# Two heads per key-major matmul, one turn for narrow tiles, and the maxima copy on ScalarE

### What is the reference?

```python
x = x + _layernorm(_L0_attn_ref(_layernorm(x), Wq, Wk, Wv, Wu, bu))     # x is (8, 512, 128)
x = x + _layernorm(_L0_ffn_ref(_layernorm(x), ...))                      # 8 experts, top 2
x = x + _layernorm(_L1_attn_ref(_layernorm(x), W_q, W_k, W_v, W_o))     # the second attention
x = x + _layernorm(_L1_ffn_ref(_layernorm(x), ...))                      # token mix
...
def _L1_attn_ref(X, W_q, W_k, W_v, W_o):        # 16 heads of 8, 4 key/value groups of 4 heads
    Xr = rope(X)
    Q = (Xr @ W_q.T)...; K = (Xr @ W_k.T)...; V = (Xr @ W_v.T)...
    scores = jnp.einsum('bghsd,bgtd->bghst', Q, K) / jnp.sqrt(jnp.float32(D_K))
    mask = jnp.triu(jnp.ones((s, s)), k=1) * -1e9
    attn = jax.nn.softmax(scores + mask, axis=-1)
    out = jnp.einsum('bghst,bgtd->bghsd', attn, V)
    ...
    return out @ W_o.T
```

### What does the change do?

In the second attention a half of the exponent pass takes both heads of a row group for half of the queries: one matmul of up to 2 x 256 columns into one bank, one mask matmul per piece that covers both heads, one exponent of both. Tiles 2 and 3 of the exponent pass, with 256 and 128 queries, then need one turn instead of two, and only the first half has the diagonal mask. The maximum pass does the same where a tile has 256 or 128 keys: two heads share a bank, one mask matmul per piece covers both, one reduction takes all four heads. A group has 6 turns instead of 8, and the semaphore counts follow. The list of misc items of the second attention is moved: oT0, oT1 and oT2 stand at the ends of units 6, 10 and 14 instead of the middles of 7, 11 and 15, and `v` after unit 7 instead of 15. In both attentions the copy of the transposed maxima goes from VectorE, in the unit after, to ScalarE, at the end of the unit.

```diff
 CAUSAL_MISC = {0: ("oT3", "finish"), 1: ("m1", "attend"), 3: ("xoT", "finish"), 4: ("out", "finish"),
-               5: ("m2", "attend"), 6.5: ("oT0", "attend"), 8: ("xT", "project"), 9: ("m3", "attend"),
-               10.5: ("oT1", "attend"), 11: ("q", "project"), 12: ("k", "project"), 13: ("m0", "prepare"),
-               14.5: ("oT2", "attend"), 15: ("v", "prepare")}
+               5: ("m2", "attend"), 6: ("oT0", "attend"), 7: ("v", "prepare"), 8: ("xT", "project"),
+               9: ("m3", "attend"), 10: ("oT1", "attend"), 11: ("q", "project"), 12: ("k", "project"),
+               13: ("m0", "prepare"), 14: ("oT2", "attend")}
...
+            TURNS_BEFORE = (0, 2, 4, 5) if causal else (0, 2, 4, 6)
+            GROUP_TURNS = 6 if causal else 8
+            HALF = T // 2
+            def narrow(t):
+                return causal and t >= NT // 2
+            def turns_of(t):
+                return range(1 if narrow(t) else 2)
+            def turn(b, u, half=0):
+                g, t = divmod(u, NT)
+                return (b * NG + g) * GROUP_TURNS + TURNS_BEFORE[t] + half
+            def span(t, half):
+                first = q0(t) + half * HALF
+                return first, min(first + HALF, T)
...
-                    pe.wait_ge(S["p_ready"], (b * UNITS + u + 1) * HG)
+                    pe.wait_ge(S["p_ready"], 2 * turn(b, u + 1))
                     if t == 0 and (b, g) != (0, 0):
                         pe.wait_ge(S["ot_ready"], b * NG + g)
                     for j in range(HG):
...
                 def score_t(b, u, half, j):
                     g, t = divmod(u, NT)
-                    h = g * HG + half * 2 + j
                     if half == 0 and j == 1 and t == 0:
                         pe.wait_ge(m_loaded[g], (b + 1) * 16 * M_DMAS)
                     if (b, u, half) != (0, 0, 0):
-                        pe.wait_ge(S["p_ready"], (b * UNITS + u) * HG + half * 2 - j)
-                    r = rows_of(h % 2, 0, ROWS)
-                    return pe.matmul(ONE_B[j][:, q0(t):T],
-                                     KO[r, b % 2, keys_at(h), t * 128:(t + 1) * 128], QO[r, b % 2, h // 2, q0(t):T],
-                                     start=True, stop=not causal)
-                def mask_t(u, half, j, piece):
-                    g, t = divmod(u, NT)
+                        pe.wait_ge(S["p_ready"], 2 * turn(b, u, half) - j)
+                    r = rows_of(j, 0, ROWS)
+                    tile = slice(t * 128, (t + 1) * 128)
+                    if causal:
+                        first, last = span(t, half)
+                        return pe.matmul(ONE_B[j][:, 0:2 * (last - first)], KO[r, b % 2, g, tile],
+                                         QO[r, b % 2, g * HG // 2:(g + 1) * HG // 2, first:last],
+                                         start=True, stop=half == 1)
+                    h = g * HG + half * 2 + j
+                    return pe.matmul(ONE_B[j][:, :], KO[r, b % 2, keys_at(h), tile], QO[r, b % 2, h // 2, :],
+                                     start=True, stop=True)
+                def mask_t(u, j, piece):
+                    t = u % NT
                     r = rows_of(j, 0, TILE_ROWS)
                     at = piece * TILE_ROWS
-                    first = q0(t) + at
-                    return pe.matmul(ONE_B[j][:, first:first + TILE_ROWS], CAUSAL[r, 1, piece, :],
-                                     CAUSAL[r, 0, piece, at:at + TILE_ROWS], start=False, stop=piece == 1)
-                def score(b, u, j):
+                    first, last = span(t, 0)
+                    dst = ONE_B[j][:, 0:2 * (last - first)].rearrange("p (k n) -> p k n", k=2)
+                    return pe.matmul(dst[:, :, at:at + TILE_ROWS], CAUSAL[r, 1, piece, :],
+                                     CAUSAL[r, 0, piece, at:at + TILE_ROWS].unsqueeze(1).to_broadcast(
+                                         [TILE_ROWS, 2, TILE_ROWS]), start=False, stop=piece == 1)
+                def score(b, u, half, j):
                     g, t = divmod(u, NT)
-                    h, i = g * HG + j, NT - 1 - t
-                    n = b * UNITS * NT + u * NT + j
-                    first = b == 0 and u == 0
-                    if first and j == 0:
+                    i = NT - 1 - t
+                    n = turn(b, u, half)
+                    if n == 0 and j == 0:
                         pe.wait_ge(filled, fills)
                         if causal:
                             pe.wait_ge(masks, 16)
-                    if j == 0 and t == 0 and g % 2 == 0:
+                    if half == 0 and j == 0 and t == 0 and g % 2 == 0:
                         pe.wait_ge(qk_loaded[g // 2], (b + 1) * 16 * QK_DMAS)
-                    if j % 2 == 0 and not first:
-                        pe.wait_ge(S["a_free"], n - 2)
-                    r = rows_of(h % 2, 0, TERM_ROWS)
-                    at = j % 2 * 512
-                    return pe.matmul(PAIR_A[j // 2][:, at:at + keys(i)], QO[r, b % 2, h // 2, i * 128:(i + 1) * 128],
-                                     KO[r, b % 2, keys_at(h), 0:keys(i)], start=True, stop=not causal)
-                def mask(u, j, piece):
-                    g, t = divmod(u, NT)
+                    if j == 0 and n >= 2:
+                        pe.wait_ge(S["a_free"], n - 1)
+                    r = rows_of(j, 0, TERM_ROWS)
+                    bank = PAIR_A[n % 2][:, j * 512:(j + 1) * 512]
+                    for k in range(2) if narrow(t) else (half,):
+                        h = g * HG + 2 * k + j
+                        at = k * HALF if narrow(t) else 0
+                        m = pe.matmul(bank[:, at:at + keys(i)], QO[r, b % 2, h // 2, i * 128:(i + 1) * 128],
+                                      KO[r, b % 2, keys_at(h), 0:keys(i)], start=at == 0, stop=not causal)
+                    return m
+                def mask(b, u, half, j, piece):
+                    t = u % NT
                     i = NT - 1 - t
-                    r = rows_of(j % 2, 0, TILE_ROWS)
+                    r = rows_of(j, 0, TILE_ROWS)
                     at = piece * TILE_ROWS
-                    first = j % 2 * 512 + i * 128 + at
-                    return pe.matmul(PAIR_A[j // 2][:, first:first + TILE_ROWS], CAUSAL[r, 2, piece, :],
-                                     CAUSAL[r, 0, piece, at:at + TILE_ROWS], start=False, stop=piece == 1)
+                    first = i * 128 + at
+                    bank = PAIR_A[turn(b, u, half) % 2][:, j * 512:(j + 1) * 512]
+                    eye = CAUSAL[r, 0, piece, at:at + TILE_ROWS]
+                    if narrow(t):
+                        dst = bank.rearrange("p (k n) -> p k n", k=2)[:, :, first:first + TILE_ROWS]
+                        return pe.matmul(dst, CAUSAL[r, 2, piece, :],
+                                         eye.unsqueeze(1).to_broadcast([TILE_ROWS, 2, TILE_ROWS]),
+                                         start=False, stop=piece == 1)
+                    return pe.matmul(bank[:, first:first + TILE_ROWS], CAUSAL[r, 2, piece, :], eye,
+                                     start=False, stop=piece == 1)
                 def opening(b, u):
                     ahead = score_unit(b, u)
                     if ahead:
-                        for j in range(NT):
-                            a = score(*ahead, j)
-                            for piece in range(2 if causal else 0):
-                                a = mask(ahead[1], j, piece)
-                            a.then_inc(S["a_full"], 1)
+                        for half in turns_of(ahead[1] % NT):
+                            for j in range(2):
+                                a = score(*ahead, half, j)
+                                for piece in range(2 if causal else 0):
+                                    a = mask(*ahead, half, j, piece)
+                                a.then_inc(S["a_full"], 1)
                     if u in plan(b):
                         misc(b, u)
...
                     st = stages(b)
                     ahead = score_unit(b, u)
-                    for half in range(2):
+                    for half in turns_of(u % NT):
                         for j in range(2):
                             if ahead:
-                                a = score(*ahead, 2 * half + j)
+                                a = score(*ahead, half, j)
                             if "attend" in st:
                                 t = score_t(b, u, half, 1 - j)
                             for piece in range(2 if causal else 0):
                                 if ahead:
-                                    a = mask(ahead[1], 2 * half + j, piece)
-                                if "attend" in st:
-                                    t = mask_t(u, half, 1 - j, piece)
+                                    a = mask(*ahead, half, j, piece)
+                                if "attend" in st and half == 0:
+                                    t = mask_t(u, 1 - j, piece)
```

(53 more changed lines are left out.)

### Where does the old version spend its time?

The page is one execution under the profiler, slowest core; times in us unless marked ns, Lnnn a source line. Parts: engine busy times, 40 slices in busy tenths (PEclk is TensorE's granted clock), DMA queues, the critical chain, the costliest instruction groups (busy, mean ns, idle before and its releaser), DMA issues.

```text
span 1144.2 us, 23161 instructions
## 1 busy us (share of the span) xinstructions
PE 969.3 (85%) x8129; PEld 474.5 (41%) x8129; DVE 889.0 (78%) x1977; ACT 698.9 (61%) x1415; POOL 576.3 (50%) x711
## 2 busy tenths in 40 slices
PE   1799999989999998519999967988999989999773
PEld 0223323323232322218877753454544444554452
DVE  4879989898988897336789896787878787777486
ACT  1278887777767687307777633655656566666532
POOL 1424446675849272542143857676667755311144
PEclk9989999999999999859999985899989899999667
DMA  8355372726444413215786752231221312300001
GB/s 208 102 157 151 136 205 82 224 102 177 125 153 137 141 71 129 99 59 185 249 260 223 233 132 73 41 97 46 53 68 38 89 37 44 78 3 3 1 29 46
DMA packets 86940, 128.30 MB, mean 112 GB/s; under 512 B 12324, under 2 KB 59684, under 8 KB 85796
## 3 DMA queue, kind: packets, MB, share of 16 engines
q1 hardware_dynamic: 82728, 118.42, 35.0%
q0 software_dynamic: 4096, 8.40, 2.5%
HBM read 64.13 MB, written 62.13 MB: 110 GB/s over the span
## 4 chain that ended last, share of the span: by engine, by line
PE 37%; DVE 9%; POOL 4%; issue 3%; ACT 3%; DMA 0%; POOLq 0%; DVEq 0%; ACTq 0%; SPq 0%
PE PV L492 6%; PE PS L535 5%; PE PS L505 3%; PE PS L1197 3%; PE PS L1199 3%; PE PS L1198 3%; PE PS L515 2%; PE PM L455 2%; PE PM L438 2%; DVE MX L698 1%; ACT arena L637 1%; PE PS L545 1%; DVE stat L252 1%; PE PM L441 1%; PE PV L1208 1%
## 5 line engine op out<-in xcount | busy, mean ns | idle before, releaser
L698 DVE TENSOR_REDUCE MX<-PS 128x2 f32<-128x1024 f32 (+3 forms) x512 | 516.7, 1015 | 123.5 <-PE PS L545 67.2
L637 ACT ACTIVATE arena<-PS 128x512 f32<-128x512 f32 (+3 forms) x1024 | 478.4, 519 | 193.2 <-PE PS L515 107.3
L505 PE MATMUL PS<-ops 50*128 50x512 bf16 (+3 forms) x1024 | 318.0, 361 | 29.0 <-ACT arena L637 20.7
L535 PE MATMUL PS<-ops 48*128 48x512 bf16 (+3 forms) x1024 | 312.2, 368 | 32.9 <-DVE MX L698 16.5
L492 PE MATMUL PV<-arena,VO 128*32 128x512 f32 (+3 forms) x2048 | 245.0, 552 | 1.2 <-ACT arena L637 1.2
L535 PEld LDWEIGHTS PS<-ops 48*128 48x128 bf16 x1024 | 82.0, 96 | 249.1 <-issue 168.8
L273 POOL TENSOR_TENSOR ve<-mv,eps 128x4 f32<-128x4 f32 x56 | 15.0, 267 | 242.9 <-DVE mv L261 242.8
L505 PEld LDWEIGHTS PS<-ops 50*128 50x128 bf16 x1024 | 88.0, 94 | 112.3 <-ACT arena L637 77.3
L545 PE MATMUL PS<-W 64*128 64x64 bf16 x1024 | 111.4, 199 | 0.0
L515 PE MATMUL PS<-W 64*128 64x64 bf16 x1024 | 110.0, 196 | 0.0
L515 PEld LDWEIGHTS PS<-W 64*128 64x128 bf16 x1024 | 89.6, 100 | 18.5 <-issue 5.6
(11 more groups left out here) (176 smaller groups left out, 1573.6 us busy)
## 6 DMA issues: line engine op xcount, KB each, us to landing
WB<-expert_weights SPq DMA_DIRECT2D x46, 512.0 KB, 5.0
grouped_rows<-RT SPq DMA_DIRECT2D x80, 256.0 KB, 2.8
ops<-scratch_q SPq DMA_DIRECT2D x64, 192.0 KB, 4.5
expert_weights<-WST SPq DMA_DIRECT2D x8, 1024.0 KB, 6.8
scratch_q<-SPL SPq DMA_DIRECT2D x16, 384.0 KB, 2.6
ops<-scratch_k SPq DMA_DIRECT2D x32, 192.0 KB, 4.2
ZTK<-grouped_rows SPq DMA_DIRECT2D x23, 256.0 KB, 4.4
grouped_rows<-YOUT SPq DMA_DIRECT2D x23, 256.0 KB, 4.5
```

The source lines that it names most:

```text
L505: return pe.matmul(ONE_B[j][:, q0(t):T], KO[r, b % 2, keys_at(h), t * 128:(t + 1) * 128], QO[r, b % 2, h // 2, q0(t):T], start=True, stop= ...
L535: return pe.matmul(PAIR_A[j // 2][:, at:at + keys(i)], QO[r, b % 2, h // 2, i * 128:(i + 1) * 128], KO[r, b % 2, keys_at(h), 0:keys(i)], s ...
L637: nc.scalar.activation(P[:, u % 4, 2 * half + j, q0(t):T], ONE_B[j][:, q0(t):T], ACT.Exp).then_inc(S["p_ready"], 1)
L698: nc.vector.tensor_reduce(MX[:, b % 2, g, i, :].rearrange("p (r k) -> p r k", r=2)[:, :, j // 2], PAIR_A[j // 2].rearrange("p (r s) -> p r ...
```

### How fast was the old version?

| | before |
|---|---|
| median of 3 executions | 1147.43 us (1147.23 to 1155.89) |
| profiled execution, span | 1146.04 us, 1144.2 us |
| granted TensorE clock, mean | 0.912 |
| busy: PE, VectorE (DVE), ScalarE (ACT) | 969.3, 889.0, 698.9 us |
| first attention, slice 180 to 240 us: PE, DVE, ACT busy, clock | 55.02, 53.72, 45.36 us of 60, 1.00 |
| second attention, slice 900 to 960 us: PE, DVE, ACT busy, clock | 55.72, 49.93, 38.09 us of 60, 0.97 |

### What did the forecast say?

It took TensorE to bound the second attention: merged turns 14 us, exponent-bank waits 5, `v` wait 6, less 2 for uneven halves, copy zero, sum -23 us, so 1124 us, range 1106 to 1143.

### Did it help?

New time over old: 0.954, so faster.

The kernel after takes 1094.86 us (median of 4 runs, 1091.1 to 1101.31), the kernel before 1147.33 us beside it: a ratio of 0.954, 95% interval 0.9467 to 0.9613.

A forecast was written before the change was run, and what follows sets the result against it.

The forecast's parts named there:

- the one for the list: Second attention: a whole unit between division and `v` removes about half of the `v` wait, 0.7 us per batch, 6 us.
- the zero for the copy: Both attentions: copying maxima on ScalarE costs about 610 ns; fewer exponents or relief of VectorE pay for it, counted zero.
- the one for the turns: Second attention's exponent pass: merged turns save 14 us, bank waits 5 us, less 2 us for tile 1: 17 us.
- TensorE bounds the second attention: Second attention, 900 to 960 us: TensorE is busy 55.72 of 60 us, while ScalarE and VectorE have slack.
- waits for the exponents: Second attention: TensorE's waits for the exponents' banks, 0.35 us per group, shrink by about 0.15 us each, 5 us in all.
- uneven halves: Second attention, tile 1: its halves become 512 and 256 columns, which takes back 2 us of the saving.
- 32 equal groups: Second attention: the saving of about 0.45 us per group was multiplied by 32 groups, giving 14 us.
- Strongest way to the other side: First attention: TensorE waits for each copy, 20 us; uneven halves eat the turns' saving; 1160 us. Slower by over 1%: 0.08.
- the price used: Second attention: a 128-column turn was priced at 0.34 us, so merging two should save about 0.27 us.

### Why was the prediction wrong in size, though right in direction?

The kernel became 52 us faster (1147.3 to 1094.9 us), and 23 us were forecast. Main cause: in the second attention TensorE does as many score columns in 5.3 us less per batch, with 112 matmuls fewer, with transposes put where it waited for ScalarE to empty the score banks, and with less time at half clock. In the four batches from the 2nd the time falls from 188.74 to 164.45 us, and 21.7 of these 24.3 us are TensorE's busy time. The moved list and the copy on ScalarE alone bring the kernel to 1121.0 us, 26 us off, and the merged turns on top of them another 26 us; in seven batches of the second attention the two shares are 16.1 and 20.8 us. Across both, 16 to 20 us hang on one stop of TensorE per batch and the half clock that follows it: with VectorE's block of four scalings spread over four units, the kernels without and with the change are only 33 us apart (1131.7 and 1099.0 us). Two terms of the sum failed: the one for the list with the zero for the copy, 6 us forecast and 26 measured, and the one for the turns, 17 forecast and 26 measured.

- **"TensorE bounds the second attention."** Right. It is busy 173.97 of 188.74 us in the four steps from the 2nd, and 152.24 of 164.45 us after.
- **"Merging turns saves 0.45 us per group, waits for the exponents 0.15 us, less 2 us for uneven halves: 17 us."** Near in an undisturbed group of the 6th and 7th batch, though with its parts exchanged, which is luck: TensorE's stretches of scores and masks sum to 4.77 us there with the list and the copy alone (from 936.70 us in its timeline) and to 4.19 us with the merged turns too (from 918.34 us), 0.6 us less, of which the unit of 256 columns gives 0.42 us (0.20 forecast) and that of 128 columns 0.12 us (0.27 forecast), while the uneven halves cost nothing (2 us in all forecast). Of this the two batches keep 3.1 us, 0.4 us per group, as TensorE's idle time in them rose from 1.9 to 4.5 us. The step that failed is to multiply by 32 equal groups. In the batches with VectorE's block the merged turns took off 3.7 us per batch, not 1.5, since they also end a stop there: with the list and the copy alone TensorE waited 10.2 us in four batches for VectorE's reductions, with the merged turns 3.4 us. The term measured 26 us.
- **"The wait of `v` falls by half, 0.7 us per batch, 6 us in all."** The most mis-sized term, with the zero for the copy: the two measured 26 us. The wait of `v` fell by more than half, from 7.8 to 1.8 us in four batches, but a wait for the load of the maxima came new there, 4.8 us. Two things were left out. The transposes, moved from mid unit to the end of the unit before, fill the time in which TensorE's next score waited for ScalarE's exponents of the tile before: 1.34 us became 0.45 and 0.34 us, three times per batch, 1.65 us of the 2.5 us that the list and the copy take off a batch without VectorE's block. And the longer stops were followed by half clock, below.
- **"The copy on ScalarE counts zero."** At full clock it does in the first attention: a batch takes 52.5 us with either copy. With the copy put back alone the kernel took 1109.9 us, though; in that trace five batches of the first attention ran at 0.90 to 0.94 and took up to 56.1 us, and seven batches of the second took 4.6 us more than with the change. Its own share is not sharply known, as the intervals of the runs overlap, and as a batch of the first attention took 52.1 us with the copy on VectorE in another trace, no more than after.
- **"Strongest way to the other side: TensorE waits for each copy in the first attention, 20 us."** It did not come: the copy took 574 ns, and the batch went from 52.3 to 52.1 us.
- **What the sum had no term for: the clock.** It counted waits at their own length. TensorE's granted clock in the kernel before, around the wait of `v`, one line per microsecond (TensorE's busy time is the second number, the clock the last but two):

```profile
937.00:938.00 1.00, 0.00 (x0) 0.00 (x0) 1.00 (x4) 0.00 (x0) 0.27 (x1) 1.00 0.00 0
938.00:939.00 1.00, 0.37 (x4) 0.37 (x4) 1.00 (x4) 0.00 (x0) 0.00 (x0) 1.00 0.70 163
939.00:940.00 1.00, 1.00 (x10) 0.71 (x11) 0.18 (x1) 0.25 (x1) 0.00 (x0) 0.87 0.13 34
940.00:941.00 1.00, 1.00 (x18) 0.62 (x16) 0.04 (x1) 0.58 (x3) 0.00 (x0) 0.50 0.00 0
...
942.00:943.00 1.00, 1.00 (x12) 0.64 (x7) 0.54 (x3) 0.95 (x3) 0.00 (x0) 0.50 0.00 0
```

  and what VectorE and TensorE did there, from their timelines:

```profile
934.82 2.79 DVE L281 TENSOR_SCALAR YM<-YM,mv,rstd 128x128 f32<-128x128 f32 x4
...
938.31 0.27 DVE L737 TENSOR_TENSOR XO<-PM,RL 128x128 f32<-128x128 f32 x1
```

```profile
938.63 1.08 PE L441 MATMUL PM<-W,XNT 128*128 128x32 f32 x8 [2.13 <-DVE XO L737]
```

  The block holds up the division, the division holds up `v`, TensorE stands 2.13 us, and about a microsecond after it resumes its clock falls to 1.2 GHz. Half clock follows this stop in all four batches (2.13, 1.40, 2.13 and 2.13 us). In the same place of the kernel after (around 864 us) TensorE stands 1.00 us for the load of the maxima and then 0.53 and 0.65 us for the reductions, with work in between, and the clock stays at 1.00. Over these four batches the time at half clock fell from 30.2 to 6.6 us. The price of such time can be read in the first attention: 54.39 us at 0.94 against 52.51 at 1.00, 1.9 us for 6.5 us at half clock. By that price, an estimate, 23.6 us less are worth 7 us in four batches, of the 24.3 us that they lose.

The Trainium skill, "TensorE: Matmul & The Clock Gate", section "HAM oscillation — how this bites in real kernels", describes a matmul loop whose waits throw the array back to half rate, and counts half of the throttled time as lost; by it the 23.6 us would be worth 11.8 us, an estimate. The trace agrees that a stop comes before the fall, and the price is lower in the first attention, 0.29 instead of 0.5 of the time at half clock; for the second attention no run shows it.

What stays open: how the 52 us divide among the four parts one by one. Put back singly they cost 13.5 (exponent turns), 15.0 (list), 17.4 (maxima turns) and 15.0 us (copy), with overlapping intervals and a sum of 61 us; in seven batches of the second attention they cost 5.9, 6.1, 9.9 and 4.6 us, 26.5 of a gain of 37. Only the halves, list and copy against turns, and the share of the block were told apart. The list without the copy was not tried. Open too are some 11 us of the gain that lie outside the traced batches of both attentions.

### What carries over to other kernels?

When a wait of the bounding engine is priced, look at its clock in the microseconds behind the wait as well, and follow the wait back to the block of another engine that caused it: whatever stands next in order behind that block can take the wait over. With the list put back it was `v` (13.5 us in four batches), with the maxima turns put back the reductions (11.3 us): one part taken back alone brought the whole stop back, in two of four cases. Before the fixed cost of a turn is read from one quick pair of rows, read the same turn in all its neighbourhoods: a 128-column half took 0.34 us behind other work and 0.74 us right behind the half before it (the price used was 0.34). And independent work on the bounding engine is worth most between two steps of a round trip with another engine.

### What did the runs show of the hardware that was not expected?

- The granted clock of TensorE fell to 0.5 after stops that ended at 796.1, 843.9, 891.2 and 938.6 us in the kernel before, of 2.13, 1.40, 2.13 and 2.13 us. The length of the stop alone does not tell it: in the kernel after the clock stayed at 1.00 through a stop of 1.80 us (up to 825.1 us), and with the copy put back it fell after one of 1.94 us in the same place (up to 831.0 us, half clock from about 833 to 839). In the four batches with these stops the time at half clock fell from 30.2 to 6.6 us; the mean over the whole kernel rose from 0.912 to 0.931, and other stretches have their part in that (0.90 to 0.97 up to the first read of PV).
- Two heads side by side in one matmul took no longer: 2 x 256 columns take 389 ns, as 512 columns of one head do when the clock is full, and an exponent of two runs takes 604 ns against 610 ns. A mask matmul of 2 x 64 columns takes 216 ns against 192 ns, and half as many of them cover the same columns. One behind the other, though, they start 0.06 us apart (862.46 and 862.52 us after) and those of 64 columns 0.03 us apart (901.64 and 901.67 us before), so in a run the columns cost the same.
